# A graph network with a five-layer gated recurrent cell: the order of work inside a slot, changed on VectorE, ScalarE and GpSimd

### Which function is being tuned?

```python
def _L0_gnn_ref(x, adjacency_matrix, alpha, W, b):
    A = adjacency_matrix * alpha[0] + jnp.eye(adjacency_matrix.shape[1], dtype=adjacency_matrix.dtype)
    d = jnp.power(A.sum(axis=2), -0.5)
    norm_A = d[:, :, None] * A * d[:, None, :]
    h = jnp.einsum('bij,bjf->bif', norm_A, x)
    return jax.nn.relu(jnp.einsum('bnf,of->bno', h, W) + b)
...
    def _gru_cell(m, h, w_ih, w_hh, b_ih, b_hh):
        gi = m @ w_ih.T + b_ih
        gh = h @ w_hh.T + b_hh
        i_r, i_z, i_n = jnp.split(gi, 3, axis=-1)
        h_r, h_z, h_n = jnp.split(gh, 3, axis=-1)
        r = jax.nn.sigmoid(i_r + h_r)
        z = jax.nn.sigmoid(i_z + h_z)
        n = jnp.tanh(i_n + r * h_n)
        return (1.0 - z) * n + z * h
    A = (adj != 0).astype(x.dtype)
    h = x
    for l in range(weight.shape[0]):
        m = jnp.einsum('bnd,de->bne', h, weight[l])
        agg = jnp.einsum('bij,bid->bjd', A, m)
        h = _gru_cell(agg, h, w_ih, w_hh, b_ih, b_hh)
    return h * mask[..., None]
x = _layernorm(x + _L0_gnn_ref(x, adj, L0_gnn_alpha, L0_gnn_W, L0_gnn_b), axis=-1)
x = _layernorm(x + _L1_gnn_ref(x, adj, nodemask, ...), axis=-1)
```

### Which lines change?

Five pieces of work change their place; nothing is added, removed or resized. On VectorE the candidate's addition now comes ahead of the new state's sum; the statistics of both layer norms, that stood between these two, go to the head of the slot; the low part of the state's pair goes from the slot's head behind the product of the reset gate (line 836 before). On ScalarE the high part of that pair goes from the end of slot n to slot n+1, behind the reset gate's sigmoid, and the scaling of a first layer's state goes to the head of the next slot. On GpSimd a first layer's sum goes behind the slot's two passes on `diff`.

```diff
--- before.py
+++ after.py
@@ -601,6 +601,10 @@
             act.wait_ge(unscale_set, 1)
 
             for n in range(LAST_SLOT + 1):
+                s = n - 1
+                if is_first_layer(s):
+                    wait(act, h0_sum_done, octet_of(s) + 1)
+                    nc.scalar.activation(h_of(s), h_of(s), ACT.Copy, scale=1.0 / MESSAGE_SCALE).then_inc(h0_done, 1)
                 if is_step(n - 1):
                     wait(act, cand_done, n)
                     wait(act, h_done, n - 2)
@@ -618,6 +622,13 @@
                 if n < 2:
                     take_conv(n + 2, HALVES)
 
+                s = n + 2
+                if is_later_layer(s):
+                    wait(act, z_mm, s - OCTETS + 1)
+                    wait(act, h_done, s - OCTETS + 1)
+                    nc.scalar.activation(half[:, s % OCTETS, 0, :], h_of(s), ACT.Copy,
+                                         scale=MESSAGE_SCALE).then_inc(half_hi_done, 1)
+
                 layernorms(n, 0)
                 if is_step(n + 1):
                     agg_hi_part(n + 1)
@@ -629,21 +640,10 @@
                     nc.scalar.activation(z_gate[:, n % 2, :], ps_rz[:], ACT.Sigmoid, bias=bias_rz[:, 1:2],
                                          scale=unscale[:, 1:2]).then_inc(z_done, 1)
 
-                if is_first_layer(n):
-                    wait(act, h0_sum_done, octet_of(n) + 1)
-                    nc.scalar.activation(h_of(n), h_of(n), ACT.Copy, scale=1.0 / MESSAGE_SCALE).then_inc(h0_done, 1)
-
                 if n < 2:
                     first_norm(n + 2)
                 if is_first_layer(n + 2):
                     first_hi(n + 2, WHOLE)
-
-                s = n + 3
-                if is_later_layer(s):
-                    wait(act, z_mm, s - OCTETS + 1)
-                    wait(act, h_done, s - OCTETS + 1)
-                    nc.scalar.activation(half[:, s % OCTETS, 0, :], h_of(s), ACT.Copy,
-                                         scale=MESSAGE_SCALE).then_inc(half_hi_done, 1)
 
         @block.vector
         def _(dve):
@@ -808,13 +808,6 @@
                 s = n + 1
                 if is_first_layer(s):
                     first_lo(s, WHOLE)
-                s = n + 2
-                if is_later_layer(s):
-                    wait(dve, half_hi_done, pairs(s))
-                    nc.vector.scalar_tensor_tensor(half[:, s % OCTETS, 1, :], h_of(s), MESSAGE_SCALE,
-                                                   half[:, s % OCTETS, 0, :], ALU.mult, ALU.subtract)\
-                        .then_inc(half_lo_done, 1)
-
                 for o in hT_at(n - 1):
                     wait(dve, hT_mm, o + 1)
                     for b in range(BATCH):
@@ -826,6 +819,11 @@
                     residual(o, 0, BATCH)
                 for o in adjT_at(n - 1):
                     add_loops(o, WHOLE)
+                for o in adjT_at(n - 4):
+                    first_statistics(o, 0, BATCH)
+                for o in hT_at(n - 2):
+                    wait(dve, w_done, quads(o))
+                    statistics(norms[1], norm_sems[1], o, 0, BATCH)
                 for o in adjT_at(n + 2):
                     degree(o, WHOLE)
 
@@ -835,6 +833,13 @@
                     wait(dve, n_done, n)
                     nc.vector.scalar_tensor_tensor(cand[:], ps_n[:], bias_hn[:], r_gate[:], ALU.add, ALU.mult)\
                         .then_inc(rh_done, 1)
+
+                s = n + 2
+                if is_later_layer(s):
+                    wait(dve, half_hi_done, pairs(s))
+                    nc.vector.scalar_tensor_tensor(half[:, s % OCTETS, 1, :], h_of(s), MESSAGE_SCALE,
+                                                   half[:, s % OCTETS, 0, :], ALU.mult, ALU.subtract)\
+                        .then_inc(half_lo_done, 1)
 
                 if n < 2:
                     for b, e in HALVES:
@@ -848,24 +853,18 @@
                 if is_step(n + 1):
                     agg_lo_part(n + 1)
 
+                if n < 2:
+                    for b, e in HALVES:
+                        first_statistics(n + 2, b, e)
+                if is_step(n):
+                    wait(dve, rh_done, n + 1)
+                    wait(dve, in_mm, n + 1)
+                    nc.vector.tensor_tensor(cand[:], ps_n[:], cand[:], ALU.add).then_inc(cand_done, 1)
+
                 s = n - 1
                 if is_step(s):
                     wait(dve, zdiff_done, s + 1)
                     nc.vector.tensor_tensor(h_of(s), n_gate[:, s % 2, :], diff[:], ALU.add).then_inc(h_done, 1)
-
-                if n < 2:
-                    for b, e in HALVES:
-                        first_statistics(n + 2, b, e)
-                for o in adjT_at(n - 4):
-                    first_statistics(o, 0, BATCH)
-                for o in hT_at(n - 2):
-                    wait(dve, w_done, quads(o))
-                    statistics(norms[1], norm_sems[1], o, 0, BATCH)
-
-                if is_step(n):
-                    wait(dve, rh_done, n + 1)
-                    wait(dve, in_mm, n + 1)
-                    nc.vector.tensor_tensor(cand[:], ps_n[:], cand[:], ALU.add).then_inc(cand_done, 1)
 
                 if n == 0:
                     degree(3, HALVES)
@@ -938,13 +937,6 @@
                         norm_scale(norms[0], norm_sems[0], 1, b, e)
 
             for n in range(LAST_SLOT + 1):
-                if is_first_layer(n):
-
-                    pool.wait_ge(half0_in[n % 2], 16 * turned_back(n))
-                    wait(pool, hT_mm, octet_of(n) - OCTETS + 1)
-                    nc.gpsimd.tensor_tensor(h_of(n), half[:, n % OCTETS, 0, :], half[:, n % OCTETS, 1, :], ALU.add)\
-                        .then_inc(h0_sum_done, 1)
-
                 s = n - 1
                 if is_step(s):
                     wait(pool, n_done, s + 1)
@@ -955,6 +947,13 @@
                     wait(pool, diff_done, s + 1)
                     wait(pool, z_done, s + 1)
                     nc.gpsimd.tensor_tensor(diff[:], diff[:], z_gate[:, s % 2, :], ALU.mult).then_inc(zdiff_done, 1)
+
+                if is_first_layer(n):
+
+                    pool.wait_ge(half0_in[n % 2], 16 * turned_back(n))
+                    wait(pool, hT_mm, octet_of(n) - OCTETS + 1)
+                    nc.gpsimd.tensor_tensor(h_of(n), half[:, n % OCTETS, 0, :], half[:, n % OCTETS, 1, :], ALU.add)\
+                        .then_inc(h0_sum_done, 1)
 
                 if n < 2:
                     for b, e in HALVES:
```

### What does the profiler show before the change?

The page is one execution under the profiler, slowest core; times in us unless marked ns, Lnnn a source line. Parts: engine busy times, 40 slices in busy tenths (PEclk is TensorE's granted clock), DMA queues, the critical chain, the costliest instruction groups (busy, mean ns, idle before and its releaser), DMA issues. The chain is left out here.

```text
span 933.1 us, 13585 instructions
## 1 busy us (share of the span) xinstructions
PE 826.1 (89%) x4953; PEld 456.2 (49%) x4953; DVE 688.5 (74%) x888; ACT 584.8 (63%) x705; POOL 578.6 (62%) x448
## 2 busy tenths in 40 slices
PE   4877999989998789999998789999999789999960
PEld 3644555545554355555554345555555344445430
DVE  5765877878787678778788768787778766676663
ACT  2464655756657775657657776756666786666635
POOL 4466755666558775755657875757547766555454
PEclk9697999999999999999999999999999999999995
DMA  8210634433232645342233355243212335333203
GB/s 219 69 30 16 130 53 91 65 89 52 46 74 41 135 91 124 59 91 46 52 67 64 65 133 140 47 91 68 46 24 46 67 91 114 58 56 68 46 0 90
DMA packets 218461, 68.90 MB, mean 74 GB/s; under 512 B 167446, under 2 KB 218396, under 8 KB 218396
## 3 DMA queue, kind: packets, MB, share of 16 engines
q1 hardware_dynamic: 216352, 67.12, 35.2%
q10 hardware_dynamic: 2044, 0.92, 0.4%
HBM read 17.70 MB, written 8.39 MB: 28 GB/s over the span
## 5 line engine op out<-in xcount | busy, mean ns | idle before, releaser
L954 POOL TENSOR_TENSOR diff<-h,n_gate 128x1024 f32<-128x1024 f32 x80 | 190.3, 2378 | 204.2 <-ACT n_gate L607 204.2
L957 POOL TENSOR_TENSOR diff<-diff,z_gate 128x1024 f32<-128x1024 f32 x80 | 189.7, 2372 | 6.3
L836 DVE SCALAR_TENSOR_TENSOR cand<-ps_n,bias_hn,r_gate 128x1024 f32<-128x1024 f32 x80 | 102.6, 1282 | 92.7 <-PE ps_n L390 69.5
L854 DVE TENSOR_TENSOR h<-n_gate,diff 128x1024 f32<-128x1024 f32 x80 | 99.6, 1245 | 77.2 <-POOL diff L957 77.2
L629 ACT ACTIVATE z_gate<-ps_rz,bias_rz,unscale 128x1024 f32<-128x1024 f32 x80 | 96.3, 1204 | 83.3 <-PE ps_rz L390 81.5
L607 ACT ACTIVATE n_gate<-cand,miscT,unscale 128x1024 f32<-128x1024 f32 x80 | 99.2, 1240 | 56.7 <-DVE cand L868 56.4
L549 ACT ACTIVATE x<-x,shift,rstd 128x128 f32<-128x128 f32 x256 | 106.9, 484 | 26.1 <-POOL shift L924 26.1
L777 DVE SCALAR_TENSOR_TENSOR agg_lo<-ps_agg,agg_hi 128x1024 f16<-128x1024 f32 x80 | 97.6, 1220 | 27.2 <-ACT agg_hi L576 27.1
L616 ACT ACTIVATE r_gate<-ps_rz,bias_rz,unscale 128x1024 f32<-128x1024 f32 x80 | 95.8, 1198 | 31.8 <-PE ps_rz L390 31.7
L576 ACT ACTIVATE agg_hi<-ps_agg 128x1024 f16<-128x1024 f32 x80 | 81.4, 1017 | 51.3 <-PE ps_agg L444 51.1
L386 PE MATMUL ps_rz<-half,w_hh_lo 128*128 128x512 f16 x320 | 97.4, 386 | 16.9 <-ACT r_gate L616 9.3
(11 more groups left out here) (108 smaller groups left out, 1406.6 us busy)
## 6 DMA issues: line engine op xcount, KB each, us to landing
out_dram<-x SPq DMA_DIRECT2D x16, 512.0 KB, 4.1
adj_raw<-in_adj_dram SPq DMA_DIRECT2D x15, 512.0 KB, 4.9
x<-in_x_dram SPq DMA_DIRECT2D x15, 512.0 KB, 5.5
nat<-half SPq DMA_TRANSPOSE x64, 4.3
adj_raw<-in_adj_dram SPq DMA_DIRECT2D x2, 256.0 KB, 4.8
x<-in_x_dram SPq DMA_DIRECT2D x2, 256.0 KB, 5.9
weight_in<-in_L_gnn_weight_dram ACTq DMA_DIRECT2D x1, 320.0 KB, 6.4
half<-nat SPq DMA_TRANSPOSE x16, 4.3
```

The lines of the kernel that those rows point to most:

```text
L836: nc.vector.scalar_tensor_tensor(cand[:], ps_n[:], bias_hn[:], r_gate[:], ALU.add, ALU.mult)\
L854: nc.vector.tensor_tensor(h_of(s), n_gate[:, s % 2, :], diff[:], ALU.add).then_inc(h_done, 1)
L954: nc.gpsimd.tensor_tensor(diff[:], h_of(s), n_gate[:, s % 2, :], ALU.subtract).then_inc(diff_done, 1)
L957: nc.gpsimd.tensor_tensor(diff[:], diff[:], z_gate[:, s % 2, :], ALU.mult).then_inc(zdiff_done, 1)
```

### What were the times without the change?

| | before |
|---|---|
| median of 3 runs | 937.63 us (937.01 to 938.04) |
| profiled execution | 935.47 us, span 933.1 us |
| TensorE (PE) busy | 826.1 us (89%) |
| VectorE (DVE) busy | 688.5 us (74%) |
| ScalarE (ACT) busy | 584.8 us (63%) |
| GpSimd (POOL) busy | 578.6 us (62%) |
| granted TensorE clock, mean | 0.96 |
| 80 candidate additions (line 868), first to last start | 60.7 to 900.5 us |

### What was predicted before the run?

TensorE was taken to bound the steady part, with gaps waiting for the candidate's addition and reset gate. The sum was 937.6 - 29 - 3 + 6 = 911.6 us, rounded to 912, range 897 to 934 us.

### What happened to the run time?

The edit saved 4.5% of the run time.

The kernel with the change takes 894.86 us (median of 4, 893.75 to 896.7) against 937.84 us before; the ratio is 0.9545, with a 95% interval of 0.9526 to 0.9564. That is 43.0 us less, and 2 us under the low end of the forecast. The profiled execution took 896.7 us, with a span of 894.9 us.

The account below looks back on a forecast made before the run.

Parts of the forecast that it names:

- the first mechanism: On DVE, h, its wait and the statistics leave the addition's front; most of TensorE's 43.9 us wait should go.
- a third of it remains: TensorE's 43.9 us wait for DVE's candidate addition: a third kept because DVE's bursts remain, 29 us counted gone.
- wait for the reset gate: TensorE's 14.0 us wait for the reset gate's sigmoid, behind tanh and addition: 3 us of it goes.
- given back for ScalarE's later work: On ScalarE the high part stands ahead of the aggregate's copy and update gate's sigmoid: 6 us lost.
- The way to the slow side: Aggregation waits 1 us for nat in most of 64 later-layer steps, update gate's sigmoid late: about 945 us; slower, chance 0.17.

### Why was the prediction wrong in its size?

The forecast was faster, 912 us with a range of 897 to 934; the measured time is 894.86 us against 937.84 us. The direction and the first mechanism hold. Two things failed: the sizes of the terms, above all that a third of the wait for the candidate's addition would stay, and the role of the move of the state's pair, which the forecast counted only as a price and which is half of the cause.

**The main cause.** The kernel is 43.0 us faster because TensorE no longer stands for the candidate's addition (its weight loads 44.7 us from 60 us on before, its matmuls 29.3 us, none after), and the move that brings this pays only together with another: the addition goes ahead of the new state's sum h on DVE, and the state's float16 pair is split behind the reset gate. The swap alone made the kernel slower, 1000.9 us. The pair's move alone made it slower too, 974.9 us. With everything but the statistics' move it took 911.6 us. The changed kernel with the pair put back took 937.1 us, which is the time of before (ratio 0.9999). Without the swap it took 921.3 us (ratio 0.9838), so the pair's move pays a part without the swap once the statistics and the first layer's sum are moved too.

**Why they need each other.** From one slot's product of the reset gate and the candidate's state part to the next one's, the order of DVE and ScalarE forms a ring: product, what DVE does up to the addition, addition, tanh, reset gate. TensorE gets the PSUM tile back at the addition, and the reset gate frees the tile that the update gate's products need. The swap takes h out of DVE's part, but with the high part still ahead of the tanh on ScalarE, h (1.22 us) and that pass (1.06 us) stay in the ring behind the addition, and TensorE's wait moves from the addition to the reset gate: 68.3 us with the swap alone, 51.8 us with only the pair put back, 14.7 us before, 5.4 us after. The pair's move takes the high part out, but puts the low part's pass into DVE's part of the ring, where h still is: the wait for the addition went to 75.6 us. Only with both is h off the ring on both engines. The ring is a reading of the timelines, not shown by a run of its own; the times and the waits of the six runs are what is measured.

**The forecast's terms, each by the waits of TensorE's weight loads from 60 us on:**

| step | forecast | measured |
|---|---|---|
| wait for the addition, "a third of it remains" | -29 us | 44.7 to 0: -44.7 us |
| wait for the reset gate | -3 us | 14.7 to 5.4: -9.3 us |
| given back for ScalarE's later work | +6 us | +14.5 us |
| sum | -26 us | -39.5 us |

The 14.5 us are three rows: the wait that the profile calls "issue" ahead of the reset gate's products, 22.1 to 30.4 us, where the matmuls' own row shows what they stand for, the update gate's sigmoid that frees their tile (5.2 us before, 12.2 us after); the wait for the reset gate's product on DVE (3.6 us before, 8.2 us after); and the wait ahead of the aggregation, 8.4 to 10.0 us.

From the first to the last of the 80 additions it was 839.8 us before and 800.8 us after, 39.0 us less. That this is so near to the 39.5 us of the table is partly luck: rows of at most 1.9 us that the table leaves out fell by 3.3 us more. Counted on the matmuls, TensorE stood still 58.9 us in that stretch before and 31.5 us after, 27.4 us less, and was busy 780.9 and 769.3 us with the same number of matmuls, 11.6 us less. What of the 11.6 us is the granted clock (0.98 and 0.99 in the two stretches) and what the modelled ends of the matmuls in front of a wait was not separated. The medians differ by 43.0 us and the spans of the two profiled executions by 38.2 us: the one before was faster than each of the four timed ones (935.47 us against 937.01 us or more), the one after the slowest of its four (896.7 us).

- **A third of the wait left: wrong.** The reason given was that DVE's bursts remain. They do, but the change also took the statistics of the layer norms (1.4 us in 28 slots) from in front of the addition. With the statistics back there the addition held TensorE 13.6 us again, 0.3 of the 44.7 us, and the time was 911.6 us: about what had been forecast for the whole. That move was named in the forecast but given no term of its own; it is worth 16.7 us.
- **The reset gate's wait, 3 us less: right mechanism, a third of its size.** The sigmoid follows the tanh, that follows the addition, and the wait fell by 9.3 us. The forecast did not see that this depends on the pair's move, without which the same wait grows by 37 us (14.7 to 51.8 us).
- **The 6 us given back for ScalarE's later work: right in kind, under half of its size.** ScalarE's share is the update gate's sigmoid, which in the longest of these waits (1.2 to 2.1 us) came late behind the high part and two groups of the layer norms' passes of 1.65 us. The forecast left out that the wait for the reset gate's product would grow: all its twelve waits, 8.2 us, are in slots in which the statistics now run on DVE at the slot's head, ahead of that product. It also left out that DVE's low part would meet GpSimd (below); what that costs was not tried.
- **The way to the slow side: its main part did not occur.** It was that the aggregation would wait about 1 us in most steps for `nat`, the turned pair, since the pair is split later, and that the update gate's sigmoid would come late. The second came to 7.0 us on the matmuls. The aggregation waited 0.9 us for `nat` in all, three times:

```profile
PE ps_agg L443 <- DMA nat<-half: 0.9, 3, 0.5
```

What stays open: without the swap, moving the statistics and the first sum besides the pair took the time from 974.9 to 921.3 us, 53.5 us, while with the swap the same two are worth 16.7 and 4.2 us. Left where they were, the statistics stand in the ring in both cases. Without the swap TensorE's wait for the addition fell with these moves from 75.6 to 33.4 us; why they cost so much more when h is there too was not separated. With the swap and without the pair's move the same two took the time from 1000.9 to 937.1 us, and there ScalarE's wait for `shift`, which GpSimd makes from the statistics, fell from 78.0 to 17.7 us. So the statistics' place is a part of why the swap alone was so slow, beside the high part ahead of the tanh; the shares were not separated.

### What carries over to other kernels?

When an engine waits for a late pass, look at what each engine that is bound to its order of work does between that pass and the next user, on every engine around the ring: a pass moved out of the way on one engine can be waited for, in order, on the next. A reordering of several parts has to be tried whole as well as part by part, since here two parts that cost 7% and 4% alone give nearly 3% together with one small further move. Small passes (1.4 us in a third of the slots) are worth a term of their own when they stand in front of the pass that holds the busiest engine.

### What was not expected of the hardware?

A DVE pass and a GpSimd pass, both with two inputs in SBUF, held each other up, one whole pass at a time in the two slots shown. Timeline of the changed kernel, GpSimd and DVE:

```profile
388.40 2.35 POOL L949 TENSOR_TENSOR diff<-diff,z_gate 128x1024 f32<-128x1024 f32 x1
...
397.85 2.36 POOL L946 TENSOR_TENSOR diff<-h,n_gate 128x1024 f32<-128x1024 f32 x1
400.29 3.23 POOL L949 TENSOR_TENSOR diff<-diff,z_gate 128x1024 f32<-128x1024 f32 x1
```

```profile
388.47 3.36 DVE L840 SCALAR_TENSOR_TENSOR half<-h,half 128x1024 f16<-128x1024 f32 x1
...
398.38 2.91 DVE L840 SCALAR_TENSOR_TENSOR half<-h,half 128x1024 f16<-128x1024 f32 x1
...
401.21 1.21 DVE L777 SCALAR_TENSOR_TENSOR agg_lo<-ps_agg,agg_hi 128x1024 f16<-128x1024 f32 x1
```

The DVE pass that began at 388.47 us, 0.07 us behind GpSimd's, ended at 391.83 us, 1.08 us after GpSimd's end at 390.75 us: that is about the 1.2 us that it takes alone. The next one began at 398.38 us inside a GpSimd pass that ended at 400.21 us, ended itself at 401.29 us, and the GpSimd pass begun at 400.29 us took 3.23 us instead of 2.35 us, to 403.52 us. Before the change this DVE pass ran at the slot's head and took 1.26 us on average, after it 2.30 us; the change moved it under GpSimd's two passes. The Trainium skill, "SBUF — State Buffer", section "SBUF: two separate sides", says that VectorE and GpSimd share a pair of ports that is locked for a whole instruction, also by a VectorE operation with two inputs in SBUF when the GpSimd operation reads SBUF. The trace agrees, with the numbers above, and the candidate's addition, whose one input is in PSUM, kept its 1.22 us (1.21 us after). How much of the 894.9 us this costs was not tried.

A wait of TensorE can cost more than its length. In the kernel with the swap alone a pair of matmuls took 1.06 us after an idle 3.47 us, at a granted clock of 0.50 from 413 to 419 us, against 0.59 us at 1.00. The seven pairs from 413.03 to 418.98 us took 5.95 us, where they follow each other every 0.43 us at the full clock, 3.0 us for seven: by this estimate the wait of 3.47 us cost some 3 us more. The mean granted clock was 0.943 in this profiled execution, the slowest of five (1010.5 us), and 0.946 to 0.949 in the other four, against 0.960 before and 0.964 after. TensorE was busy 843.3 us there against 826.1 us before, with the same matmuls. So a part of the 63 us that the swap alone cost goes with the clock, which in the slot shown fell behind the wait.
